# Renumbering the state duos of a selective scan, with three buffers each way and inverse roots on VectorE

### What does this kernel compute?

```python
def ffn(x):                                   # Wg, Wu: 1792 x 512, Wd: 512 x 1792, int4 with scales of groups of 128
    return (silu(x @ Wg.T) * (x @ Wu.T)) @ Wd.T

def mamba(x):                                 # D = 1024 channels, N = 16 states, R = 32
    u, gate = split(x @ W_in.T, 2)
    u = silu(causal_conv4(u) + conv_b)
    dt, B, C = split(u @ Wx.T, [R, R + N])    # each then through an rms norm with weights
    delta = softplus(dt @ Wdt.T + dt_bias)
    for t in tokens:                          # per channel d and state n
        state = exp(delta[t, d] * A[d, n]) * state + delta[t, d] * u[t, d] * B[t, n]
        y[t, d] = sum_n state[d, n] * C[t, n]
    return ((y + u * D) * silu(gate)) @ W_out.T

x = x + 0.5 * ffn(layernorm(x)); x = x + mamba(layernorm(x)); x = x + 0.5 * ffn(layernorm(x))
```

### What does the change do?

The duos keep their number and their work, but are numbered by phase (a pair of states) first and by pair of channel tiles within it, so that four duos of a phase share one slice of B and C, and the broadcast loads of B and C carry two states instead of four. GpSimd may weigh three duos ahead and VectorE may be three products ahead of the sums. The power on GpSimd goes away: VectorE makes the inverse root by a shift, a linear step and three Newton rounds of three instructions each, every one of which waits for the one before it, and the shift of the norm as well. PLAN moves three duos out of ("m", 3) and puts one each into (2, 1), ("g", 2) and (2, 2).

```diff
-PER_PASS = 2 * TURNS
-PER_CHUNK = PASSES * PER_PASS
+PHASES = N // QN
+PER_CHUNK = PHASES * TURNS
 DUOS = NC * PER_CHUNK
 DUO = 2 * QN + 1
+
+AHEAD = 3
+BEHIND = 3
...
-    ("m", 3): (1, [2, 2, 1, 1, 1, 1, 0, 0], [1, 1]),
-    (2, 1): (0, [0, 1, 1, 1, 1, 1, 1, 1, 1, 1, 1, 1, 1, 1]),
-    ("g", 2): (1, [0, 1, 1, 1, 1, 1, 0, 1]),
-    (2, 2): (1, [1, 1, 1, 1, 1, 1, 1, 1, 1, 1, 0, 0, 0, 1]),
+    ("m", 3): (1, [1, 1, 1, 1, 1, 0, 0, 0], [1, 1]),
+    (2, 1): (0, [0, 2, 1, 1, 1, 1, 1, 1, 1, 1, 1, 1, 1, 1]),
+    ("g", 2): (1, [1, 1, 1, 1, 1, 1, 0, 1]),
+    (2, 2): (1, [1, 1, 1, 1, 1, 1, 1, 1, 1, 1, 1, 1, 0, 0]),
...
 def place(d):
+
     c, q = divmod(d, PER_CHUNK)
-    p, q = divmod(q, PER_PASS)
-    return c, p, q // 2, q % 2
+    phase, jj = divmod(q, TURNS)
+    return c, phase, jj
...
-        bcr = scanbuf[:, 0:16 * T].rearrange("p (s w n t) -> p s w n t", s=2, w=2, n=2 * QN)
-        wbuf = scanbuf[:, 16 * T:24 * T].rearrange("p (k n t) -> p k n t", k=4, n=QN)
-        zbuf = scanbuf[:, 24 * T:32 * T].rearrange("p (h n s t) -> p h n s t", h=2, n=QN, s=2)
+        bcr = scanbuf[:, 0:8 * T].rearrange("p (s w n t) -> p s w n t", s=2, w=2, n=QN)
+        wbuf = scanbuf[:, 8 * T:(8 + 4 * AHEAD) * T].rearrange("p (k n t) -> p k n t", k=2 * AHEAD, n=QN)
+        zbuf = scanbuf[:, (8 + 4 * AHEAD) * T:].rearrange("p (z n s t) -> p z n s t", z=BEHIND, n=QN, s=2)
...
-            def norm_rstd(stage):
-                m = STAGES.index(stage)
-                g.wait_ge(var_s, TT * (m + 1))
-                nc.gpsimd.tensor_tensor(rstd, var, neghalf[:, 0:TT], ALU.pow).then_inc(rstd_s, 1)
-                g.wait_ge(rstd_s, m + 1)
-                nc.gpsimd.tensor_tensor(shift, negmean, rstd, ALU.mult).then_inc(shift_s, 1)
...
-                c, p, jj, h = place(d)
-                if jj == 0 and h == 0:
-                    g.wait_ge(bc_s[p % 2], 32 * ((PASSES * c + p) // 2 + 1))
-                if p == 0 and h == 0:
+                c, phase, jj = place(d)
+                if jj == 0:
+                    g.wait_ge(bc_s[phase % 2], 32 * ((PHASES * c + phase) // 2 + 1))
+                if phase == 0:
                     g.wait_ge(du_s, TURNS * c + jj + 1)
-                if d >= 2:
-                    g.wait_ge(scan_s, 2 * (d - 1))
-                nc.gpsimd.tensor_tensor(wbuf[:, 2 * h:2 * h + 2, :, :],
+                if d >= AHEAD:
+                    g.wait_ge(scan_s, 2 * (d - AHEAD + 1))
+                slot = 2 * (d % AHEAD)
+                nc.gpsimd.tensor_tensor(wbuf[:, slot:slot + 2, :, :],
                                         u2[:, c % 2, 2 * jj:2 * jj + 2, :].unsqueeze(2).to_broadcast([P, 2, QN, T]),
-                                        bcr[:, p % 2, 0, QN * h:QN * h + QN, :].unsqueeze(1).to_broadcast([P, 2, QN, T]),
+                                        bcr[:, phase % 2, 0, :, :].unsqueeze(1).to_broadcast([P, 2, QN, T]),
                                         ALU.mult).then_inc(w_s, 1)
...
             def add_up():
 
                 d = summed[0]
                 summed[0] += 1
-                c, p, jj, h = place(d)
+                c, phase, jj = place(d)
                 g.wait_ge(z_s, d + 1)
-                nc.gpsimd.tensor_tensor(zbuf[:, h, 0, :, :], zbuf[:, h, 0, :, :], zbuf[:, h, 1, :, :], ALU.add).then_inc(zz_s, 1)
-                if p == 0 and h == 0:
+                z = zbuf[:, d % BEHIND, :, :, :]
+                nc.gpsimd.tensor_tensor(z[:, 0, :, :], z[:, 0, :, :], z[:, 1, :, :], ALU.add).then_inc(zz_s, 1)
+                if phase == 0:
                     g.wait_ge(yi_s, DT * c + 2 * jj + 2)
                 g.wait_ge(zz_s, d + 1)
                 if d:
                     g.wait_ge(sum_s, d)
                 yj = y2[:, c % 2, 2 * jj:2 * jj + 2, :]
-                nc.gpsimd.tensor_tensor(yj, yj, zbuf[:, h, 0, :, :], ALU.add).then_inc(sum_s, 1)
+                nc.gpsimd.tensor_tensor(yj, yj, z[:, 0, :, :], ALU.add).then_inc(sum_s, 1)
...
-                    weigh_up_to(summed[0] + 3)
+                    weigh_up_to(summed[0] + 1 + AHEAD)
...
-                    delta_u(TAIL[stage], 0)
-                    weigh_up_to(summed[0] + 2)
-                    for jj in range(1, TURNS):
+                    for jj in range(TURNS):
                         delta_u(TAIL[stage], jj)
+                        if jj < AHEAD:
+                            weigh_up_to(summed[0] + jj + 1)
...
-                if ("m", c) not in PREPARED:
-                    norm_rstd(("m", c))
                 duos(before)
                 for j in range(DT):
                     duos(tiles[j])
-                    if j == NORM_AT:
-                        norm_rstd(nxt)
-                g.wait_ge(ms_s, 3 * (c + 1))
-                if c:
-                    g.wait_ge(sn_s, 3 * TT * c)
-                nc.gpsimd.tensor_tensor(rms[:], ms[:], neghalf[:, :].rearrange("p (a b) -> p a b", a=3), ALU.pow).then_inc(rms_s, 1)
...
-                while m < NC * PASSES and m // PASSES < stored[0] and (m < 2 or decayed[0] > PER_PASS * (m - 1) + (m % PASSES > 0)):
-                    c, p = divmod(m, PASSES)
-                    if p == 0:
+                while m < NC * PHASES and m // PHASES < stored[0] and (m < 2 or decayed[0] > TURNS * (m - 1)):
+                    c, phase = divmod(m, PHASES)
+                    if phase == 0:
                         act.wait_ge(bcst_s, 16 * (c + 1))
                     if m >= 2:
-                        act.wait_ge(z_s, PER_PASS * (m - 1))
+                        act.wait_ge(z_s, TURNS * (m - 1))
                     for w in range(2):
                         act.dma_start(bcr[:, m % 2, w, :, :],
-                                      bc_dram[c, w * N + p * 2 * QN:w * N + (p + 1) * 2 * QN, :].partition_broadcast(P)).then_inc(bc_s[m % 2], 16)
+                                      bc_dram[c, w * N + phase * QN:w * N + (phase + 1) * QN, :].partition_broadcast(P)).then_inc(bc_s[m % 2], 16)
                     loaded[0] = m = m + 1
...
+            rooted = [0]
+
+            def inverse_root(out_, value, t, done):
+
+
+
+                def step():
+                    rooted[0] += 1
+                    dve.wait_ge(root_s, rooted[0])
+
+                step()
+                nc.vector.tensor_scalar(t.bitcast(I32), value.bitcast(I32), 1, None, ALU.arith_shift_right).then_inc(root_s, 1)
+                step()
+                nc.vector.tensor_scalar(out_.bitcast(I32), t.bitcast(I32), -1.0, float(0x5F3759DF), ALU.mult, ALU.add).then_inc(root_s, 1)
+                for i in range(3):
+                    step()
+                    nc.vector.tensor_tensor(t, out_, out_, ALU.mult).then_inc(root_s, 1)
+                    step()
+                    nc.vector.scalar_tensor_tensor(t, t, -0.5, value, ALU.mult, ALU.mult).then_inc(root_s, 1)
+                    step()
+                    nc.vector.scalar_tensor_tensor(out_, t, 1.5, out_, ALU.add, ALU.mult).then_inc(done if i == 2 else root_s, 1)
...
-                for tt in range(TT):
-                    nc.vector.tensor_scalar(negmean[:, tt:tt + 1], mv[:, tt, 0:1], -1.0, None, ALU.mult)
-                    nc.vector.tensor_scalar(var[:, tt:tt + 1], mv[:, tt, 1:2], LN_EPS, None, ALU.add).then_inc(var_s, 1)
+                nc.vector.tensor_scalar(var, mv[:, :, 1], LN_EPS, None, ALU.add).then_inc(root_s, 1)
+                inverse_root(rstd, var, root[:, 0:TT], rstd_s)
+                dve.wait_ge(rstd_s, m + 1)
+                nc.vector.scalar_tensor_tensor(shift, mv[:, :, 0], -1.0, rstd, ALU.mult, ALU.mult).then_inc(shift_s, 1)
...
             def times_c(d):
 
-                c, p, jj, h = place(d)
-                lo = 2 * QN * p + QN * h
-                if jj == 0 and h == 0:
-                    dve.wait_ge(bc_s[p % 2], 32 * ((PASSES * c + p) // 2 + 1))
+                c, phase, jj = place(d)
+                lo = QN * phase
+                if jj == 0:
+                    dve.wait_ge(bc_s[phase % 2], 32 * ((PHASES * c + phase) // 2 + 1))
                 dve.wait_ge(scan_s, 2 * d + 2)
-                if d >= 2:
-                    dve.wait_ge(sum_s, d - 1)
-                nc.vector.tensor_tensor(zbuf[:, h, :, :, :].rearrange("p n s t -> p s n t"), st[:, :, :, :],
-                                        bcr[:, p % 2, 1, QN * h:QN * h + QN, :].unsqueeze(1).to_broadcast([P, 2, QN, T]),
+                if d >= BEHIND:
+                    dve.wait_ge(sum_s, d - BEHIND + 1)
+                nc.vector.tensor_tensor(zbuf[:, d % BEHIND, :, :, :].rearrange("p n s t -> p s n t"), st[:, :, :, :],
+                                        bcr[:, phase % 2, 1, :, :].unsqueeze(1).to_broadcast([P, 2, QN, T]),
                                         ALU.mult).then_inc(z_s, 1)
...
-                for tt in range(TT):
-                    nc.vector.tensor_scalar(ms[:, 0, tt:tt + 1], ms[:, 0, tt:tt + 1], 0.25 / R, RMS_EPS, ALU.mult, ALU.add).then_inc(ms_s, 1)
```

(49 more changed lines are left out.)

### Where does the old version spend its time?

One profiled execution on the slowest core, in us unless ns is written; L12 is line 12 of the kernel. 1 busy time (PEld: TensorE's weight loads), 2 busy tenths in 40 slices (PEclk: granted clock), 3 DMA queues, 4 the chain that ended last, 5 costly groups with the idle time before them and its releaser, 6 DMA issues. The chain is left out here.

```text
span 1008.4 us, 12715 instructions
## 1 busy us (share of the span) xinstructions
PE 828.9 (82%) x4296; PEld 574.3 (57%) x4296; DVE 723.4 (72%) x1298; ACT 424.5 (42%) x1018; POOL 675.5 (67%) x450
## 2 busy tenths in 40 slices
PE   3897779959699778859976799686899768999798
PEld 2665656637566445746644466475566446666565
DVE  5862629968569989777989699785499987962222
ACT  5421654336564435564443344364544434421100
POOL 3220029978679999958999699795599996940000
PEclk9998889969799989978999899777799888999799
DMA  9984220105110225410114201032101240004000
GB/s 310 330 277 170 82 85 1 43 11 167 34 39 4 61 80 163 115 44 1 42 69 130 69 26 43 26 88 55 59 26 43 84 147 1 1 7 141 1 1 21
DMA packets 45378, 78.02 MB, mean 77 GB/s; under 512 B 4449, under 2 KB 19041, under 8 KB 45313
## 3 DMA queue, kind: packets, MB, share of 16 engines
q1 hardware_dynamic: 40704, 60.43, 19.6%
q10 hardware_dynamic: 4608, 16.78, 4.9%
HBM read 72.87 MB, written 4.33 MB: 77 GB/s over the span
## 5 line engine op out<-in xcount | busy, mean ns | idle before, releaser
L404 POOL TENSOR_TENSOR scanbuf<-u,scanbuf 128x1024 f32<-128x1024 f32 x128 | 301.6, 2357 | 67.2 <-DVE st L837 46.4
L561 ACT ACTIVATE dA<-delta,a_sb 128x256 f32<-128x256 f32 x512 | 222.1, 469 | 228.7 <-DVE st L837 225.4
L1126 PE MATMUL acc<-wd,hT_f 128*128 128x512 f32 x448 | 222.3, 624 | 26.2 <-issue 13.1
L1112 PE MATMUL gu<-xT_f,wg 128*128 128x256 f16 x1344 | 179.8, 288 | 34.3 <-DVE xT_f L814 21.2
L1112 PEld LDWEIGHTS gu<-xT_f,wg 128*128 128x128 f16 x1344 | 137.2, 103 | 112.7 <-issue 69.1
L837 DVE TENSOR_TENSOR_SCAN st<-dA,carry,scanbuf 128x256 f32<-128x256 f32 x256 | 177.2, 742 | 28.4 <-POOL scanbuf L404 14.0
L837 DVE TENSOR_TENSOR_SCAN st<-dA,scanbuf 128x256 f32<-128x256 f32 x256 | 161.2, 682 | 48.7 <-ACT dA L561 25.5
L415 POOL TENSOR_TENSOR scanbuf<-scanbuf 128x512 f32<-128x512 f32 x128 | 162.5, 1270 | 18.5 <-DVE scanbuf L850 18.5
L1112 PE MATMUL gu<-xT_f,wu 128*128 128x256 f16 x1344 | 172.7, 280 | 0.0
L422 POOL TENSOR_TENSOR y<-y,scanbuf 128x512 f32<-128x512 f32 x128 | 162.3, 1268 | 10.9
L850 DVE TENSOR_TENSOR scanbuf<-st,scanbuf 128x1024 f32<-128x1024 f32 x128 | 156.7, 1224 | 5.1
(11 more groups left out here) (83 smaller groups left out, 665.9 us busy)
## 6 DMA issues: line engine op xcount, KB each, us to landing
stream<-in_wstream SPq DMA_DIRECT2D x96, 256.0 KB, 2.7
scanbuf<-bc_scratch ACTq DMA_DIRECT2D x32, 512.0 KB, 4.8
stream<-diag_scratch SPq DMA_DIRECT2D x24, 256.0 KB, 2.6
scanbuf<-in_gate_q SPq DMA_DIRECT2D x6, 512.0 KB, 5.6
scanbuf<-in_gate_s SPq DMA_DIRECT2D x6, 512.0 KB, 6.7
scanbuf<-in_up_q SPq DMA_DIRECT2D x6, 512.0 KB, 7.2
scanbuf<-in_up_s SPq DMA_DIRECT2D x6, 512.0 KB, 8.2
y<-in_down_q SPq DMA_DIRECT2D x12, 256.0 KB, 4.1
```

Source lines behind the costliest of these rows:

```text
L404: nc.gpsimd.tensor_tensor(wbuf[:, 2 * h:2 * h + 2, :, :], u2[:, c % 2, 2 * jj:2 * jj + 2, :].unsqueeze(2).to_broadcast([P, 2, QN, T]), bcr ...
L561: ins = nc.scalar.activation(dA[s][:, i, :], delta2[:, c % 2, 2 * jj + s, :], ACT.Exp, scale=a_sb[:, p, 2 * jj + s, QN * h + i:QN * h + i ...
L1112: ins = nc.tensor.matmul(gu[s][:, which, :], w[:, a, k, bass.ds(it * 256 + s * P, P)], xT16[:, b, k, :], start=(k == 0 and a == b), stop=( ...
L1126: ins = nc.tensor.matmul(acc[tt][:, :], hT[:, s, tt * P:(tt + 1) * P], tile(wd, it * 2 + s), start=starts, stop=ends)
```

### How fast was the old version?

| what | value |
|---|---|
| time, median of 3 runs | 1012.21 us (1009.41 to 1012.85) |
| profiled execution, its own time | 1010.13 us |
| span of its profile | 1008.4 us, mean granted clock 0.912 |
| TensorE matmul busy | 828.9 us (82%) |
| VectorE busy | 723.4 us (72%) |
| GpSimd busy | 675.5 us (67%) |
| ScalarE busy | 424.5 us (42%) |

### What did the forecast say?

The prediction took coupled in-order queues, with VectorE and GpSimd both nearly full between 160 and 900 us, to bound the kernel. It summed 1012 - 15 - 10 - 5 + 18 = 1000 us, range 984 to 1017 us.

### Did it help?

The kernel now needs 3.6% more time.

The changed kernel takes 1046.89 us, median of 4 runs (1045.4 to 1051.38), against 1010.92 us for the kernel before (4 runs). The ratio is 1.0361, with a 95% interval of 1.0339 to 1.0383: slower by 36 us, where 1000 us was predicted.

A forecast was written before the change was run, and what follows sets the result against it.

The forecast's parts named there:

- What bounds the kernel: Between 160 and 900 us: four coupled in-order queues, VectorE and GpSimd both nearly full, TensorE never the only limit.
- The share of the new work that counts: Of 42 us of roots on VectorE, 18 us fall where VectorE is the limit or nothing hides them.
- The length of the chain: Each root: eleven dependent VectorE instructions of 0.16 us plus some 0.03 us gap, 2.1 us; 20 norms make 42 us.
- strongest way to the other side: VectorE-limited middle: all 42 us on the path, 25 us back, about 1029 us; half likelier, near 1018 us; slower 0.22.
- What is given back: About 5 us each in ("m", 1), ("m", 2), ("m", 3), 15 us; about 2 us at five other norms, 10 us.
- the place that the prediction argued from: In ("m", 3), variance ready at 687.1 us, ScalarE is held before the normalisation; VectorE idles 7.52 us for its tanh.
- The buffers, the loads and the order: Third buffers and smaller loads at the start of a chunk give perhaps 5 us more.

### Why was the prediction wrong?

The main cause of the loss is that VectorE, whose in-order queue paces the scans and the FFNs, was given twenty serial chains of small instructions. With all of the change kept but the roots put back on GpSimd the kernel took 1011.3 us (ratio 1.0032); with nothing but the roots moved to VectorE it took 1042.39 us (1.0337), against 1046.89 us (1.0361) for the whole change.

- *What bounds the kernel.* The prediction said that VectorE and GpSimd are both nearly full between 160 and 900 us, and that the kernel is coupled. Over that stretch VectorE is busy for 606 (82%), GpSimd for 633 (86%) and TensorE for 612 (83%) of 740 us, so none of them is nearly full on average. In an FFN with scans beside it they nearly are, and the prediction drew no consequence from it. The busy time in 40 us of the kernel before (window, its length, then busy us and instructions of TensorE's matmuls, TensorE's weight loads, VectorE, ScalarE and GpSimd, the granted clock, the DMA share and GB/s):

```profile
600.00:640.00 40.00, 35.47 (x204) 22.42 (x203) 37.53 (x68) 16.37 (x40) 39.35 (x25) 0.99 0.07 27
```

  VectorE is busy for 37.53 and GpSimd for 39.35 of 40 us: VectorE has 2.5 us left for new work there. Between the transposes of (1,1) and those of ("g", 3) it is busy 668 of 778.7 us before and 709 of 809.0 us after (durations summed from the timeline): of 41 us of new work the idle time took up 11 us, and 30 us lengthened the stretch.

- *The share of the new work that counts.* This term failed: the prediction had 42 us of root on VectorE and let 18 us of it count, the rest hidden. A kernel that kept its roots on GpSimd and made the same chain on VectorE for nobody took 1039.16 us (ratio 1.0299): 30 us lost, with the norms hardly later than before. With one Newton round instead of three the kernel took 1024.35 us (1.0153), so the last 24 us of chain cost about 21 us, and the first 38 us cost 15 us. That VectorE's idle time takes up the first part is the likely reason, and not shown.

- *The length of the chain.* An unheld step of 0.20 us was foreseen (0.19 us in the estimate). Two things were left out: the chain has the variance and the shift beside the root's eleven steps, 2.57 us in all where the four instructions of before took 0.36 us, and instructions of the root are held while GpSimd is in one of its own. In the changed kernel 17 instructions are held, for 17.8 us together beyond their own time, and one norm takes 7.7 us. VectorE's queue is in the 16 layer norms for 59.0 us instead of 5.8 us, and for about 2 us more in each of four rms norms: 62 us, not 42. The prediction's strongest way to the other side had the direction right, but it priced the kernel at 1018 to 1029 us: it put all of a chain that was too short onto the path and still took 25 us back.

- *What is given back.* This term failed too, and by more. The prediction had 15 us from ("m", 1) to ("m", 3) and 10 us from five other norms, since a root on VectorE would not stand in GpSimd's queue. Nothing came back: the roots alone moved made the kernel 34 us slower, and the chain made for nobody, with the roots left in GpSimd's queue, 30 us. In the place that the prediction argued from, VectorE's idle time did fall from 7.52 us to 2.39 us. But the time from the variance to VectorE's next work fell there to 3.8 us with the roots back on GpSimd, to 4.9 us in the whole change and only from 7.9 to 7.5 us with the roots alone moved, so other parts of the change shortened it. Over the ten norms whose transposes follow at once, the time from the statistics to the normalisation rose from 28.0 to 35.8 us, and to 38.8 us with the roots alone moved. Where GpSimd's queue was empty the power and the shift took 1.2 us against some 2.4 us on VectorE; where it was full, the wait in its queue came back as a hold on VectorE's instructions. With the roots alone moved, ("m", 1), ("m", 2) and ("m", 3) took 45.8, 45.2 and 55.2 us against 46.9, 44.4 and 54.2 us: no gain of 15 us. Together the forecast of 12 us faster missed the measured 36 us slower by 48 us: by these runs, as an estimate, 29 us of it are these gains (25 us expected, and the roots moved cost 4 us more than the chain for nobody), 12 us the share that counts (18 us expected, 30 us measured), and 7 us the buffers and the rest (5 us expected, 2 us lost).

- *The buffers, the loads and the order.* The prediction had 5 us from them, and these did not come. With them and the new table, and the roots on GpSimd, the kernel is 0.1 to 0.5% slower than before. The wait of VectorE's scans for GpSimd's products went from 30.0 us to 21.9 us in total there, and the kernel was no faster for it. Which of the parts costs the small rest was not tried.

### What carries over to other kernels?

Before work is moved off an engine because its queue is in the way, read the busy share of the engine that takes it in the stage where it will stand: in this kernel, where VectorE was busy for 94% of an FFN with scans beside it, 62 us of serial chains cost 36 us, and the last 24 us of them about 21 us. Small dependent instructions count by their start-to-start step, not by their data. A scratch copy of the new work, added to the old kernel and read by nobody, prices such a move before anything is rewritten. Where GpSimd is busy with large instructions, check whether the new VectorE instructions read two tensors in SBUF, or are one-input steps such as a tensor_scalar on two elements per partition; the queue that one leaves may be met again as a hold.

### What did the runs show of the hardware?

- A VectorE instruction of 0.16 to 0.17 us took 0.85 to 2.3 us, 17 times in the changed kernel, when it began while GpSimd ran one of its large instructions (512 or 1024 elements per partition, 1.3 or 2.4 us), and ended with it. It happened to one-input forms on two elements per partition (f32 and int32) and to forms with two SBUF tensors. It did not happen to 288 one-element instructions with scalars per partition, nor to the kernel's 512 scans, which take one input from PSUM and one from SBUF (at most 0.76 us), nor to the statistics of the norms, one input of 512 elements per partition (32 instructions, at most 0.70 us). The kernel before wrote the variance column by column, 0.14 us each and never held; the merged form of two columns was held five times, up to 2.29 us.
- Beside GpSimd's short instructions there was no hold. In the kernel with the chain that nobody reads, 76 small VectorE instructions began while GpSimd made its power on two or six elements per partition (0.70 or 1.32 us), 51 of them with two SBUF inputs, and none took over 0.18 us.
- A dependent step of one small instruction costs 0.20 us from start to start, and one of two one-element instructions with a scalar per partition 0.37 us, since each of these takes 0.21 us.
- The loss is not proportional to the added time in VectorE's queue, and not fixed by it alone: 1.5% for about 38 us of it (one Newton round instead of three), 3.6% for 62 us (the whole change), 3.3% for 67 us (the whole change with the old table), 3.4% for 68 us (the roots alone moved), 3.0% for 69 us (the chain that nobody reads) and 4.4% for 74 us (each step of the layer norm's root cut into two instructions of one element).
